# Laying out each loaded group of x, of its transpose and of the fused weights as one block of memory

**Profiler page.** One profiled execution on the slowest core, in us unless ns is written; L12 is line 12 of the kernel. 1 busy time (PEld: TensorE's weight loads), 2 busy tenths in 40 slices (PEclk: granted clock), 3 DMA queues, 4 the chain that ended last, 5 costly groups with the idle time before them and its releaser, 6 DMA issues.

```text
span 243.4 us, 4800 instructions; the slowest of 8 cores (239.3 to 243.4 us)
## 1 busy us (share of the span) xinstructions
PE 213.9 (88%) x1467; PEld 166.8 (69%) x1467; DVE 175.3 (72%) x655; ACT 175.0 (72%) x476; POOL 49.4 (20%) x69
## 2 busy tenths in 40 slices
PE   5699999999999989999999988979999897999700
PEld 2477888989786668674788776564867675789600
DVE  0158989899877477665556889799768847269992
ACT  2046789783676388857857825657698999989795
POOL 0329211111100000000000043004304020726472
PEclk9689999999999999999999999999999999999965
DMA  5989100000000000000000000000000000000023
GB/s 89 264 256 318 41 2 3 0 1 3 1 3 0 1 0 1 0 3 0 0 0 3 0 1 3 0 1 3 1 3 0 4 0 0 3 0 4 1 65 109
DMA packets 6859, 7.22 MB, mean 30 GB/s; under 512 B 1201, under 2 KB 5809, under 8 KB 6578
## 3 DMA queue, kind: packets, MB, share of 16 engines
q1 hardware_dynamic: 6544, 6.76, 9.8%
q10 hardware_dynamic: 290, 0.15, 0.2%
HBM read 5.85 MB, written 1.05 MB: 28 GB/s over the span
## 4 chain that ended last, share of the span: by engine, by line
PE 58%; ACT 16%; DVE 14%; issue 6%; DMA 3%; POOL 2%; POOLq 0%; ACTq 0%; SPq 0%; DVEq 0%
PE bank L1071 8%; PE bank L1046 4%; ACT gate L1088 3%; ACT raw L1322 3%; PE bank L703 3%; PE bank L1024 3%; PE bank L667 3%; PE bank L1026 3%; PE bank L1025 3%; DMA x<-in_xT_dram 3%; PE bank L541 3%; ACT raw L1313 3%; DVE mlp_st L296 2%; PE bank L676 2%; PE bank L1201 2%
## 5 line engine op out<-in xcount | busy, mean ns | idle before, releaser
L1088 ACT ACTIVATE gate<-bank,cols 128x512 f32<-128x512 f32 (+2 forms) x78 | 40.7, 563 | 13.6 <-PE bank L1071 10.9
L1492 POOL TENSOR_TENSOR tr_rstd<-tr_var,half 128x4 f32<-128x4 f32 x12 | 12.3, 1029 | 132.2 <-DVE tr_var L311 132.1
L1071 PE MATMUL bank<-state,raw 128*128 128x256 f32 (+2 forms) x96 | 28.3, 439 | 0.3 <-DVE state L1144 0.2
L1024 PE MATMUL bank<-token_high,W_high 128*128 128x256 f32 (+2 forms) x60 | 22.3, 372 | 1.9 <-ACT gate L1088 1.8
L1322 ACT ACTIVATE raw<-bank,tr_top 128x128 f32<-128x128 f32 x64 | 22.7, 409 | 0.0
L1071 PEld LDWEIGHTS bank<-state,raw 128*128 128x128 f32 x96 | 17.6, 190 | 7.0 <-issue 2.9
L1025 PE MATMUL bank<-token_high,W_low 128*128 128x256 f32 (+2 forms) x60 | 19.7, 328 | 0.0
L1026 PE MATMUL bank<-token_low,W_high 128*128 128x256 f32 (+2 forms) x60 | 19.7, 328 | 0.0
L1322 ACT ACTIVATION_READ_ACCUMULATOR raw<-bank,tr_top 128x1 f32 x64 | 16.0, 250 | 0.0
L1102 ACT ACTIVATE gate<-cell 128x512 f32<-128x512 f32 (+2 forms) x22 | 11.1, 511 | 6.1 <-DVE cell L1134 4.5
L835 POOL TENSOR_TENSOR rstd<-var,half 128x4 f32<-128x4 f32 x8 | 8.1, 1015 | 31.1 <-DVE var L311 26.6
(11 more groups left out here) (220 smaller groups left out, 576.8 us busy)
## 6 DMA issues: line engine op xcount, KB each, us to landing
raw<-in_lstm_dram SPq DMA_DIRECT2D x2, 1024.0 KB, 13.8
x<-in_xT_dram SPq DMA_DIRECT2D x4, 256.0 KB, 6.5
X<-in_x_dram SPq DMA_DIRECT2D x4, 256.0 KB, 7.0
out_dram<-x SPq DMA_DIRECT2D x8, 128.0 KB, 1.8
Wlate<-in_late_dram SPq DMA_DIRECT2D x1, 704.0 KB, 12.8
rep<-in_affine_dram SPq DMA_DIRECT2D x1, 384.0 KB, 12.6
Wfuse<-in_fuse_dram SPq DMA_DIRECT2D x2, 128.0 KB, 4.3
bg<-bpart SPq DMA_DIRECT2D x9, 0.5 KB, 1.7
```

The lines of the kernel that those rows point to most:

```text
L1024: nc.tensor.matmul(bank(t, k, b, g), t["W_high"][:, q, g, :], high, start=True, stop=False)
L1071: nc.tensor.matmul(bank(t, k, b, g), t["raw"][:, 1, q * GATES + g, :], view(L["state"], k, b), start=False, stop=True) \
L1088: nc.scalar.activation(view(L["gate"][g], k, b), bank(t, k, b, g), ACT.Tanh if g == G else ACT.Sigmoid, bias=t["cols"][:, q * GATES + g:q ...
L1492: nc.gpsimd.tensor_tensor(rs[:, :], var[:, :], t["half"][:, :], ALU.pow).then_inc(s["norms"][n]["rstd_ready"], 1)
```

**Old kernel.**

| what | value |
|---|---|
| time before, median of 3 (range) | 245.96 us (245.67 to 246.09) |
| span of the profiled execution, slowest core (core 1) | 243.4 us |
| spans of all cores | 239.3 to 243.4 us |
| PE busy | 213.9 us, 88% |
| VectorE, ScalarE busy | 175.3 us, 175.0 us (72% each) |
| chain that ended last, by engine | PE 58%, ACT 16%, DVE 14%, issue 6%, DMA 3% |
| DMA packets | 6859, 7.22 MB; under 512 B 1201, under 2 KB 5809 |
| transpose of x, 4 loads of 256 KB | 6.5 us from issue to landing (median) |
| x, 4 loads of 256 KB | 7.0 us |
| adjacency, 1 load of 128 KB | 6.4 us |
| fused weights, 2 loads of 128 KB | 4.3 us |
| first use of x, the first residual (core 1) | starts at 23.29 us |
| end of the squared sums on VectorE, then start of TensorE's sum of them (core 1) | 11.06 us, 12.30 us |

**Task.**

```python
def _L0_gnn_ref(x, adj_mask, Wqkv, Wo):
    qkv = x @ Wqkv
    q, k, v = jnp.split(qkv, 3, axis=-1)
    scores = jnp.einsum('btd,bsd->bts', q, k) * scale + adj_mask
    scores = jnp.where(causal, scores, NEG)
    attn = jax.nn.softmax(scores, axis=-1)
    y = jnp.einsum('bts,bsd->btd', attn, v)
    return y @ Wo
...
x = _layernorm(x + _L0_gnn_ref(x, adj, L0_gnn_Wqkv, L0_gnn_Wo))
x = _layernorm(x + _L1_gnn_ref(x, adj, L1_gnn_W, L1_gnn_a))      # graph attention
x = _layernorm(x + _L2_gnn_ref(x, adj, ...))                     # two graph convolutions, LSTMs over skips 1 to 4
x = _layernorm(x + _L3_gnn_ref(x, adj, adj, ...))                # Chebyshev step, four-head attention, MLP
```

**Modification.** The host packs x, its transpose and the fused weights in another order of axes. Before, x lay as graph, node, feature, so that a partition (node) of a group read four runs of 512 B; the transpose lay as feature, graph, node over all 16 graphs of the core, so that a partition read one run of 2 KB with the next partition's 8 KB further on; the fused weights lay as row, matrix, column with four matrices, so that a partition of a half read 1 KB of every 2 KB. After, each group of x and of the transpose and each half of the weights is one block, partition by partition, and a load reads it from its first byte to its last. The tiles on the chip, the bytes, the order of the loads and every operation stay as they are.

```diff
--- before.py
+++ after.py
@@ -337,13 +337,13 @@
     late, parts = load_lists(a, t)
 
     def load_x(g):
-        sync.dma_start(group(t["X"], g), a["x"][g * GROUP:(g + 1) * GROUP, :, :].rearrange("b t c -> t b c")) \
+        sync.dma_start(group(t["X"], g), a["x"][g]) \
             .then_inc(s["x_loaded"][g], 16)
 
     def load_xT(g):
-        sync.dma_start(group(t["xT0"], g), a["xT"][:, g * GROUP:(g + 1) * GROUP, :]).then_inc(s["xT_loaded"][g], 16)
+        sync.dma_start(group(t["xT0"], g), a["xT"][g]).then_inc(s["xT_loaded"][g], 16)
     for j in range(2):
-        sync.dma_start(t["Wfuse"][:, 2 * j:2 * j + 2, :], a["fuse"][:, 2 * j:2 * j + 2, :]).then_inc(s["fuse_loaded"][j], 16)
+        sync.dma_start(t["Wfuse"][:, 2 * j:2 * j + 2, :], a["fuse"][j]).then_inc(s["fuse_loaded"][j], 16)
         load_xT(j)
     sync.wait_ge(s["fuse_loaded"][0], 16)
     load_x(0)
@@ -1754,11 +1754,14 @@
     def as_columns(rows):
 
         return rows.reshape(-1, P).T
+    def in_groups(*axes):
+
+        return given["x"].reshape(-1, GROUP, P, P).transpose(*axes)
     Wq, Wk, Wv = _np.split(given["L0_gnn_Wqkv"], 3, axis=1)
     lstm = _np.stack([given["L2_gnn_Wih"], given["L2_gnn_Whh"]]).reshape(2, SKIPS * GATES, P, P)
     packed = dict(
         adjs=_np.stack([given["adj"], given["adj"].T], axis=1),
-        fuse=_np.stack([Wq.T, Wk.T, Wv.T, given["L0_gnn_Wo"]], axis=1),
+        fuse=_np.stack([_np.stack([Wq.T, Wk.T], axis=1), _np.stack([Wv.T, given["L0_gnn_Wo"]], axis=1)]),
         gat=_np.stack([given["L1_gnn_W"], given["L1_gnn_W"].T], axis=1),
         cols=_np.concatenate([as_columns(given[n]) for n in ("L2_gnn_bih", "L3_gnn_b1", "L1_gnn_a", "L2_gnn_bhh", "L3_gnn_be2")], axis=1),
         brow=_np.stack([given[n] for n in ("L3_gnn_be2", "L3_gnn_bc", "L3_gnn_bo", "L3_gnn_b2", "L2_gnn_bg0", "L2_gnn_bg1")]),
@@ -1767,11 +1770,11 @@
                               for n in ("L2_gnn_Wg0", "L2_gnn_Wg1", "L3_gnn_W1", "L3_gnn_W2", "L3_gnn_Wc", "L3_gnn_Wq",
                                         "L3_gnn_Wk", "L3_gnn_Wv", "L3_gnn_Wo")], axis=1),
         affine=_np.stack([given["L3_gnn_" + n] for n in ("g1", "be1", "g2", "be2", "g3", "be3")]),
-        x=given["x"], xT=given["x"].transpose(2, 0, 1))
+        x=in_groups(0, 2, 1, 3), xT=in_groups(0, 3, 1, 2))
     for name, arr in packed.items():
         for core in range(CORES):
-            mine = slice(core * NG * GROUP, (core + 1) * NG * GROUP)
-            share = _np.ascontiguousarray(arr[mine] if name == "x" else arr[:, mine] if name == "xT" else arr)
+            mine = slice(core * NG, (core + 1) * NG)
+            share = _np.ascontiguousarray(arr[mine] if name in ("x", "xT") else arr)
             in_maps[core][f"in_{name}_dram"] = share
         args[name] = nc.dram_tensor(f"in_{name}_dram", share.shape, _mybir.dt.from_np(arr.dtype), kind="ExternalInput").ap()
     out = nc.dram_tensor("out_0_dram", [NG * GROUP, P, P], _mybir.dt.float32, kind="ExternalOutput").ap()
```

**Outcome.** New time over old: 0.9956, so close to no change.

Timed side by side in 20 runs each, the kernel takes 244.73 us after the change and 245.69 us before: a ratio of 0.9956, 95% interval 0.994 to 0.9972, so 0.4% faster. The medians are of all runs, while the ratios and all else that is drawn from timed runs leave out the slow ones (among the 20 after those of 267.65 and 271.69 us, where cores of one die had a lower granted clock).

What follows compares the result with a forecast made beforehand. The prediction took the first transpose load's late landing on the slowest core as the bound: 245.96 - 1.0 is 244.96, say 245.0 us, a quarter of up to 3.8 us gained; range 242.3 to 246.6 us.

Steps and rivals of the forecast that it cites:

- Where the change acts: First transpose load heads core 1's chain of waits: issued at 1.18 us, lands 6.41 us later; denser reads may land it sooner.
- fewer packets behind the transpose: At the start, 1,536 of 6,859 packets go, which might let the first transpose land sooner; no separate size given.
- A late landing is paid twice: Core 1's start: TensorE waits, then runs at 1.2 GHz; first product takes 2.04 us against 0.86 us later on.
- x off the path: Packets of x grow from 512 B to 2 KB, but x is wanted only at the first residual, 23 us in.
- A quarter of 3.8 us arrives: Slowest core: early landing brings up to 3.8 us (243.4 against 239.6 and 239.3 us); a quarter, about 1.0 us, expected.
- 242.5 us if the clock never falls: Whole kernel: time could be 242.5 us, instead of 245.0 us, if TensorE's granted clock never falls.
- The way to a slower kernel: Larger x packets delay the adjacency by 2.1 us; sums have 1.2 us slack, TensorE waits 0.9 us: 246.9 us; slower 0.21.

**Why the prediction was right.**

The prediction was 245.0 us, 1.0 us less than before, with 242.3 to 246.6 us as its range; measured were 244.73 us after and 245.69 us before, ratio 0.9956 (0.994 to 0.9972).

**The cause.** The change is faster because the transpose of x is no longer read with a pitch of 8,192 bytes from partition to partition, so that on every core its first group is there when TensorE gets to it. With the transpose alone in blocks the kernel took 244.14 us against 245.58 us (ratio 0.9951, 0.9921 to 0.9982), the whole gain of the change; with x alone 246.03 us and with the fused weights alone 246.17 us, both no gain. With no blocks at all, but 512 bytes of padding that make the pitch 8,704 bytes, it took 244.21 us against 246.31 us (0.9913, 0.9894 to 0.9932). So it is the pitch of 8,192 bytes, and neither the packets, which stay at 2 KB, nor the extent of 1 MB. With blocks padded to a pitch of 4,096 bytes it took 245.98 us against 246.31 us (0.9987, 0.9965 to 1.0009), which points to powers of two above the length of a run; the blocks themselves have a pitch of 2,048 bytes, a power of two as well, but without gaps.

The rates bear this out: between 3 and 4 us three or four of the eight cores moved less than 150 GB/s in each of the four kernels with a pitch of 8,192 or 4,096 bytes, and no core less than 163 GB/s in the four without (all three in blocks, the transpose alone in blocks, the padding to 8,704 bytes, the adjacency issued at once). The spans of the cores in the timed runs fit in part. Of 243 us or more were 22% of them before, 5% with the transpose alone, 32% with x alone and 36% with the weights alone; in a second set, 47% before, none with the pitch of 8,704 bytes and 22% with 4,096, so that the last had fewer slow cores than before and yet no gain.

The Trainium skill, page "DMA: Bandwidth & Descriptors", section "Latency and other measured facts", states that row pitches at large powers of two slow DMA copies (207 GB/s at 512 KiB down to 103 at 4 and 8 MiB in its measurement), that padding by 4 KiB restored the full rate, and it advises that or a contiguous layout; it calls the cause, streams that fall on the same memory channels, an inference. The runs here agree with the remedy at a far smaller pitch, 8 KB with runs of 2 KB, and with 512 bytes of padding; where in the memory the streams meet, no run here shows.

**Where the change acts: right.** The prediction put the load of the first transpose at the head of the chain of the slowest core, and took the low rate between 3 and 4 us (35 GB/s while the DMA engines were busy for 0.60 of the time) as room. After the change core 1 moves 244 GB/s in that microsecond and starts the first product on the transpose at 4.92 us instead of 7.73 us. The other half of its alternative, fewer packets behind the transpose, does nothing: with x alone in blocks four cores still started that product between 6.34 and 7.22 us.

**A late landing is paid twice: right.** On core 1 before, TensorE waited 3.04 us for the transpose and then took 2.04 us for a pair of matmuls that takes 1.02 us at the higher level of the clock. The 0.86 us that the prediction set beside it is only the part of such a pair that lay on the chain of waits.

**x off the path: right.** Its first use is at 23 us, and x alone in blocks gave 1.001 (0.9986 to 1.0034).

**A quarter of 3.8 us arrives: right in size, by luck.** The prediction took the distance from the slowest core to the two quickest, 3.8 us, as the most that an early transpose can bring, and expected a quarter of it without a reason. That the start carries to the end holds closely: in all 48 cores of the kernels before and after, the three with one load in blocks and the one with the adjacency issued at once, the span is the start of the second group's scores plus 226.0 to 226.3 us (17.30 us and 243.4 us on core 1 before, 16.39 and 242.6 us on core 0 after).

But the two quickest cores were not quick by the transpose: three others had it as early (first product at 5.17 to 5.34 us, against 5.68 and 5.76 us) and ended at 241.4 to 242.4 us, at most 2.0 us and for the slowest of them 1.0 us ahead of 243.4 us. What set the quick ones apart was the causal mask, which GpSimd makes as soon as the adjacency has landed, at 8.0 and 7.8 us against 8.8 to 9.9 us. The reason for about 1 us is thus a second wait that starts elsewhere: the adjacency, issued by another queue once the first half of the weights has landed, lands at 8.4 to 9.6 us, and the mask and the constants behind it hold TensorE for 1.5 us more (9.60 to 11.13 us on core 0). It was the last wait on five of eight cores already before the change, and on all eight after. So the change cured the three cores that waited for the transpose, core 1 started its second scores at 15.14 us instead of 17.30 us, and the kernel's time is now set by the adjacency, and by whether the clock falls while TensorE waits for it. With the adjacency issued at once, on top of the change, the kernel took 240.89 us against 245.58 us (0.9807, 0.9772 to 0.9843). By the two ratios that is 1.5%, about 3.7 us, below the change alone (0.9956): there the rest lay.

**242.5 us if the clock never falls: this step failed.** It has no sum behind it, and it took the transpose for the only long wait ahead of the scores. After the change TensorE on the slowest core still idles from 8.15 to 11.13 us for the adjacency's sake, the granted clock goes to 0.50 in the stretch from 12 to 13 us, and the first scores take 2.00 us. With the adjacency issued at once the record of the clock shows no fall on any core up to 15 us, the first scores took 1.10 us on core 1, and the kernel 240.89 us.

**The way to a slower kernel: did not come.** The larger packets of x were to delay the adjacency until the kernel took 246.9 us, 0.4% more and outside the prediction's own range. With x alone in blocks the mask started at 9.4 us in the mean of the cores where it started at 9.1 us, one execution each, which is no more than such executions differ; the time just excludes 0.4% (upper bound 1.0034). The 1.2 us that this step allowed between the squared sums made from the adjacency and TensorE's use of them were read on core 1, which waited for the transpose; on the five cores that waited for the adjacency there was none.

**What stays open.** Whether the power-of-two pitch delays the adjacency as well: in the profiled executions the mask starts at 9.1 to 9.7 us in the mean with a pitch of 8,192 or 4,096 bytes and at 9.0 to 9.3 us without, one execution each, which overlap. It would explain that the pitch of 4,096 bytes gained nothing with only one late core, but it was not isolated. Padding also moves the tensors behind it in memory, and no run separates that from the pitch.

**What to carry to other kernels.**

When the loads at the start of a kernel move far fewer bytes than the same engines do a few microseconds later, look at the pitch from partition to partition: here 512 bytes of padding were worth as much as a new layout, and making the packets of x four times larger, which no early step waits for, was worth nothing. With several cores the kernel's time is that of the worst one, so ask on each core which load ends the start: curing one load uncovers the next. Compare the quickest cores by every load and not only by the one that is changed. Taking the wait off the issue of the adjacency was worth more than three times the change in layout (1.5% against 0.4%).

**What was unexpected of the hardware.**

A pitch of only 8 KB between runs of 2 KB costs this kernel 0.5% to 0.9% of its time (0.9951 with blocks, 0.9913 with padding), and it does so at the start: the DMA engines of core 1 moved 35 GB/s from 3 to 4 us with a pitch of 8,192 bytes and 244 GB/s with blocks. And the adjacency's landing depends on what has been issued before it: 3.0 us when issued first, 5.5 us on the same core when issued at 2.8 us behind the others.

A granted clock of 1.00 in a stretch can mean that there is no record. Core 6 before, timeline:

```profile
7.25 2.04 PE L659 MATMUL bank<-x,Gqk 128*128 128x512 f32 x2 [2.04 <-DMA x<-in_xT_dram]
...
14.32 1.02 PE L659 MATMUL bank<-x,Gqk 128*128 128x512 f32 x2
```

Both rows are the pair of matmuls that multiplies the transpose. It takes twice as long at 7.25 us, though the stretches read 1.00 at both places. The trace's record of the clock begins on this core only at 13.80 us, and what lies before it is read as 1.00. Over the 64 cores of the eight profiled executions the record begins between 3.96 and 13.80 us, and each matmul of this pair that ended before it took 1.06 to 1.22 us, against 0.59 to 0.70 us where the record shows the higher level: TensorE had not yet risen from the lower one. With the adjacency issued at once the record begins at 7.04 us on core 4, and the pair that starts there at 5.17 us takes 2.04 us. The five cores on which it begins after 10 us had all waited for the transpose, for 0.7 to 2.0 us. So read the length of a known matmul beside the clock before a 1.00 at the start of a kernel is taken for full speed.
